# Prologue of an adaLN transformer block: x behind the first modulation block, a semaphore per block, the cast of wv on ScalarE, low parts behind high parts

## The chip, the cores and the metric

The kernel runs on one core of one Trainium2 chip. The metric is the device time of one execution in microseconds (us), median over runs; less is better.

## What is computed

x has shape (2, 1024, 512). The parts of the reference that the prologue begins are these:

```python
mod = (_silu(L0_c) @ L0_wmod).reshape(L0_c.shape[0], 6, 1, -1)
sa, ca, ga, sb, cb, gb = (mod[:, 0], mod[:, 1], mod[:, 2], mod[:, 3], mod[:, 4], mod[:, 5])
h = _layernorm(x, axis=-1) * (1 + ca) + sa
x = x + ga * _L0_attn_ref(h, ...)
h = _layernorm(x, axis=-1) * (1 + cb) + sb
x = x + gb * _L0_ffn_ref(h, ...)
```

Attention has 16 heads of 32 with q, k and v as products of h with Wqkv; the feed-forward part is a mixture of 32 experts (4 of them per token) with a shared expert. The prologue computes the modulation, h (transposed) and v; attention and the rest come behind it.

## The kernel before

`prologue` (L194) is one block of five engine programs, and `attention` (L483) is a later block: a barrier lies between them. All tokens (2 x 1024) are 16 tiles of 128 rows, in GROUPS = 4 groups of 4 tiles. Products are made accurate by splitting an operand in a rounded high part and the low part that is left (`wv_h`, `wv_l`; `hth`, `htl`), so a value product of one tile and one slice k of 128 of the 512 inputs is three matmuls: high by high, high by low, low by high. A tile has 12 of them, a group 48.

What each engine does, in program order:

- **SyncE** (L266) issues all loads on one queue: c, then for k = 0 to 3 the first third of the modulation weights (`wm`, two blocks of 512 columns each, L269) and x tile k (L271) in turn, then all of wv (L272). Behind these come x tiles 4 to 15 (L279), each held until the xhat of four tiles earlier is written, since `x_sb` has four places; ahead of tiles 8 and 12 two blocks of the rest of wmod (L277), held until TensorE has used the place.
- **VectorE** (L405): silu of c; for a group the statistics of each tile (BN_STATS, BN_AGGR), variance plus epsilon (`veps`), and, when GpSimd has raised it to -0.5 (`rstd`), xhat of the four tiles (L429). Then the two rows of the first modulation result out of PSUM (L462), and, when TensorE has turned them into columns, `mod_t` (L465, L467). In the loop, the layer norm of the next group comes first (L471), in group 0 with `low_wv` (L457) between its variance and its xhat, and the four low parts of this group's h (L476) after it.
- **TensorE** (L320): modulation with blocks 0 to 3 (L328), columns of the rows (L339), transposes of group 0 (L350, 16), then for each group the transposes of the next group, the value products of this one (L366), and in groups 0 and 1 half of the rest of the modulation. `s_wm` is one semaphore for each half of `wm`, and blocks 0 and 1 (2 and 3) share one: TensorE waits for both to land.
- **ScalarE** (L377): exp for silu; then per k `hmod` and `hth` (L395, L397), both from the transposed tile with the columns as scale and bias, and one copy of a value tile of the group before (L386).
- **GpSimd** (L292): constants, `rstd` per group (L305), the cast of wv to its high part (L315) behind `rstd` of group 0, and the split of the first wqk (L309, L311).

The order of value tile 0 of group 0 is guarded by `s_wvs` (both parts of wv) and `s_modc` (its bank is that of the modulation rows), and every k of a group's first tile by `s_hh` and `s_hl`, the semaphores of high and low parts.

Of the kernel before, what the change touches and what calls it, by code (L numbers as in the profile page):

```python
# [20 lines left out]
ALU = mybir.AluOpType  # L21
ACT = mybir.ActivationFunctionType
AX = mybir.AxisListType
F32 = mybir.dt.float32
# [169 lines left out]
def prologue(nc, x, wqk, wv, c, wmod, mod_rows, xe_d, ident, hth, htl, v_all, wqk_h, wqk_l):  # L194
# [3 lines left out]
    with ExitStack() as ctx:  # L198
# [34 lines left out]
        s_c = sem("c_loaded")  # L233
        s_wm = [sem("wmod_loaded0"), sem("wmod_loaded1")]
# [59 lines left out]
        def _(eng):  # L294
# [19 lines left out]
            eng.wait_ge(s_wv, 16)  # L314
            eng.tensor_copy(wv_h[:], wv_raw[:]).then_inc(s_wvs, 1)  # L315
# [6 lines left out]
        def _(eng):  # L322
            def modulation(bank, count, buffer, counts, tiles):
                for k in tiles:
                    eng.wait_ge(s_wm[buffer(k)[0]], counts[k])
# [11 lines left out]
            for s in range(2):  # L337
                for k in range(KT):
                    mm = eng.transpose(ps_modt[s][:, k * B:(k + 1) * B],  # L339
                                       rows[32 * s:32 * s + B, 0, k * P:(k + 1) * P],  # L340
                                       ident[32 * s:32 * s + B, 32 * s:32 * s + B])
            mm.then_inc(s_modt, 1)
# [11 lines left out]
            def values(g):  # L354
                for n in range(4):
# [15 lines left out]
            for g in range(GROUPS):  # L371
                if g + 1 < GROUPS:
                    transposes(g + 1)
                values(g)
                if g < 2:
                    modulation(ps_rest, 4, lambda k: (k % 2, 0), (48, 48, 64, 64), (2 * g, 2 * g + 1))
# [28 lines left out]
        def _(eng):  # L405
# [8 lines left out]
            def layer_norm(g, between=None):  # L414
                ge(eng, s_xh, 4 * g)
                for n in range(4):
                    eng.wait_ge(s_x[n], 16 * (g + 1))
# [1698 lines left out]
```

## Time and profile before

| | us |
|---|---|
| median of 3 runs | 1300.95 |
| lowest, highest | 1297.89, 1301.26 |
| the profiled execution | 1299.95 |
| its span | 1298.2 |
| TensorE busy in the span | 1227.5 (95%) |
| VectorE busy | 742.9 (57%) |
| ScalarE busy | 535.0 (41%) |
| GpSimd busy | 530.6 (41%) |

The span is what the profiler saw between the first and the last event; the device time lies around it. The mean granted clock of TensorE over the span is 0.965 of full speed. The prologue is the first 86 us of the span. PE is TensorE's matmul, PEld its weight load, DVE VectorE, ACT ScalarE, POOL GpSimd, SP SyncE.

### The profile page before, as it was taken

The page shows a single profiled execution, that of the slowest core. Times are in us where ns is not written, and L with a number is a line of the kernel's source. Part 1 is how long each engine was busy: PE and PEld are TensorE (multiplying, and loading weights), DVE is VectorE, ACT ScalarE, POOL GpSimd, SP SyncE. Part 2 cuts the span into 40 slices and gives each one's busy share as a digit, 9 for nine tenths or more (in the row PEclk, how much of TensorE's full clock was granted, in tenths as well). Part 3 has the DMA queues.
Part 4 walks back from the last instruction along what each step waited for, and adds up shares of the span by engine and source line. Part 5 has one row for each costly group of instructions (what it writes and reads, how often), then busy time and mean ns, then how long its engine had stood idle before and what let it go on. Part 6 is the DMA issues. An engine that isn't in the chain of part 4 may idle for free. (4 is left out here: it accounts for less than half of the span.)

```text
span 1298.2 us, 17340 instructions
## 1 busy us (share of the span) xinstructions
PE 1227.5 (95%) x6120; PEld 762.8 (59%) x6120; DVE 742.9 (57%) x1367; ACT 535.0 (41%) x916; POOL 530.6 (41%) x343
## 2 busy tenths in 40 slices
PE   3998999999999999999978999999999989999896
PEld 2774555554555555554336888776666555567675
DVE  5537666666666666667756877752221322227786
ACT  2530455555555555556634644422222122222341
POOL 2131456666666666657640354460000000027670
PEclk8995999999999999999987999999999999999899
DMA  6614223223333222223324673419888788946540
GB/s 248 228 43 105 60 67 75 71 71 75 75 75 72 70 67 62 55 53 84 103 82 146 203 259 120 178 35 374 341 332 333 282 309 333 351 140 198 176 158 33
DMA packets 78174, 199.31 MB, mean 154 GB/s; under 512 B 22759, under 2 KB 31591, under 8 KB 73225
## 3 DMA queue, kind: packets, MB, share of 16 engines
q1 hardware_dynamic: 67464, 188.72, 44.0%
q0 software_dynamic: 10624, 9.50, 2.5%
q8 instruction: 49, 0.80, 0.3%
q14 instruction: 37, 0.30, 0.1%
HBM read 156.63 MB, written 41.16 MB: 152 GB/s over the span
## 5 line engine op out<-in xcount | busy, mean ns | idle before, releaser
L766 POOL TENSOR_TENSOR acc<-probs 128x1024 f32<-128x1024 f32 x126 | 298.4, 2388 | 189.3 <-PE ps_o L860 186.1
L976 DVE TENSOR_REDUCE mx<-ps_s 128x1 f32<-128x512 f32 x512 | 317.2, 683 | 89.2 <-PE ps_s L812 87.7
L951 ACT ACTIVATE probs<-ps_t 128x512 f32<-128x512 f32 x512 | 271.3, 599 | 143.5 <-PE ps_t L830 126.6
L812 PE MATMUL ps_s<-stack 96*128 96x512 f32 x512 | 220.6, 453 | 5.2 <-issue 3.9
L830 PE MATMUL ps_t<-stack 98*128 98x512 f32 x512 | 206.7, 414 | 3.1 <-ACT probs L951 3.1
L812 PEld LDWEIGHTS ps_s<-stack 96*128 96x128 f32 x512 | 98.1, 196 | 102.4 <-DVE mx L976 62.4
L830 PEld LDWEIGHTS ps_t<-stack 98*128 98x128 f32 x512 | 96.3, 190 | 69.8 <-ACT probs L951 41.3
L841 PE MATMUL ps_o<-probs,v_all 128*32 128x512 f32 x1024 | 136.4, 605 | 0.0
L1481 POOL MEMSET e_gu<- 128x4096 f32 x1 | 3.5, 3521 | 259.3 <-PE ps_b L1610 259.3
L2059 DVE TENSOR_TENSOR gu<-sil,ps_up 128x512 f32<-128x512 f32 x44 | 30.1, 685 | 130.0 <-PE ps_up L1572 107.0
L1468 POOL DMA_INDIRECT xe_d<-h,slot_i x64 | 72.0, 1125 | 59.9 <-DVE slot_i L1907 42.5
L1773 ACT ACTIVATE gu_h<-gu 128x512 fp32r<-128x512 f32 x44 | 27.8, 631 | 153.0 <-DVE gu L2059 153.0
L1489 POOL DMA_INDIRECT e_gu<-ye_d,slots x64 | 74.1, 1158 | 34.6 <-issue 19.3
L1572 PE MATMUL ps_gate<-h2h,ws_h 128*128 128x512 f32 x176 | 73.4, 417 | 8.1 <-DVE ws_l L1914 6.0
L1586 PE MATMUL ps_acc<-ws_h,gu_h 128*128 128x512 f32 x176 | 72.0, 409 | 5.0 <-DVE part L1949 5.0
L967 DVE TENSOR_TENSOR part<-ps_s,part 128x512 fp32r<-128x512 f32 x32 | 22.0, 691 | 89.1 <-ACT part L924 89.1
L1572 PE MATMUL ps_up<-h2h,ws_h 128*128 128x512 f32 x176 | 71.7, 407 | 0.0
L1914 DVE TENSOR_TENSOR ws_l<-ws_raw,ws_h 128x1536 fp32r<-128x1536 f32 x35 | 61.4, 1755 | 16.9 <-ACT ws_h L1706 16.9
L1572 PE MATMUL ps_gate<-h2l,ws_h 128*128 128x512 f32 x176 | 70.6, 401 | 0.0
L1572 PE MATMUL ps_gate<-h2h,ws_l 128*128 128x512 f32 x176 | 70.4, 400 | 0.0
L1572 PE MATMUL ps_up<-h2h,ws_l 128*128 128x512 f32 x176 | 69.3, 394 | 0.0
L1586 PE MATMUL ps_acc<-ws_l,gu_h 128*128 128x512 f32 x176 | 69.3, 394 | 0.0
(246 smaller groups left out, 1999.8 us busy)
## 6 DMA issues: line engine op xcount, KB each, us to landing
e_gu<-in_wgu SPq DMA_DIRECT2D x16, 2816.0 KB, 9.8
ws_raw<-in_wsh SPq DMA_DIRECT2D x35, 768.0 KB, 6.2
stack<-part SPq DMA_DIRECT2D x184, 128.0 KB, 2.3
e_da<-in_wd_a SPq DMA_DIRECT2D x16, 1024.0 KB, 6.0
e_db<-in_wd_b SPq DMA_DIRECT2D x16, 384.0 KB, 7.5
x_sb<-in_x SPq DMA_DIRECT2D x16, 256.0 KB, 4.3
wm<-in_wmod SPq DMA_DIRECT2D x4, 1024.0 KB, 6.8
xe_d<-zero SPq DMA_DIRECT2D x16, 256.0 KB, 8.8
```

The costliest lines, as they stand in the source:

```text
L766: eng.tensor_tensor(acc[:, hd, :], old, new, ALU.add).then_inc(s_add[hd], 1)
L812: eng.matmul(bank(what), stack[0:STACK, u % SLOTS3, hd, qt * P:(qt + 1) * P], stack[0:STACK, u % SLOTS3, 2 + hd, cc * HALF:(cc + 1) * HALF ...
L830: eng.matmul(ps_t[tile % BANKS][:], stack[:, u % SLOTS3, 2 + hd, kt * P:(kt + 1) * P], stack[:, u % SLOTS3, hd, cc * HALF:(cc + 1) * HALF] ...
L841: mm = eng.matmul(ps_o[HN * g:HN * (g + 1), 0, :], v_all[:, QT * (u // NI) + kt, head:head + HN], probs[:, (QT * u + kt) % RING, hd, cc * ...
L951: eng.activation(probs[:, (QT * u + kt) % RING, hd, cc * HALF:(cc + 1) * HALF], ps_t[tile % BANKS][:], ACT.Exp, scale=SCALE).then_inc(s_ex, 1)
L976: eng.tensor_reduce(mx[:, u % 2, at, cc:cc + 1], bank(("S", u, m)), AX.X, ALU.max)\
L1468: eng.indirect_dma_start(out=xe_d, out_offset=index, in_=h2[:, q, r], in_offset=None, bounds_check=SLOTS - 1, oob_is_err=False).then_inc(s ...
L1489: eng.indirect_dma_start(out=got[t % GOT][k], out_offset=None, in_=ye_d, in_offset=bass.IndirectOffsetOnAxis(ap=slots[:, t, k:k + 1], axis=0),
L1572: mm = eng.matmul(bank[:], w[:, SLOT[n], col:col + P], h[:, k, c * HALF:(c + 1) * HALF], start=(k == 0 and m == 0), stop=(k == KT - 1 and ...
L1586: mm = eng.matmul(acc[q][:], g[:, n % 2, q * P:(q + 1) * P], w[:, SLOT[n], 2 * D:3 * D], start=(j == 0 and m == 0), stop=(j == FT - 1 and ...
L1914: eng.tensor_tensor(w_l[:, SLOT[n]], w_raw[:, i % 2], w_h[:, SLOT[n]].bitcast(F32), ALU.subtract).then_inc(s_ws, 1)
L2059: eng.tensor_tensor(gu[:], sil[:], ps_u[:], ALU.mult).then_inc(s_gu, 1)
```

## The change

SyncE loads the four first tiles of x directly behind the first block of wmod, and blocks 1 to 3 behind these. Each of the four blocks has a semaphore of its own (`s_wf`), and `s_wm` counts only the later blocks. The cast of wv moves from GpSimd to ScalarE, behind its exp. TensorE turns the rows into columns between tiles 1 and 2 of the transposes of group 0, and does value tile 0 before the transposes of group 1 instead of after them. VectorE's order up to xhat of group 1 is written out: statistics of tile 4, mod_t, statistics of tile 5, `low_wv`, and then low parts 0 and 1 each followed by the statistics of a tile, veps, low parts 2 and 3, and xhat last. Groups 1 to 3 keep their order.

```diff
@@ sync
             for k in range(KT):
                 eng.dma_start(wm[:, k // 2, (k % 2) * 2 * D:(k % 2 + 1) * 2 * D], wm_t[k][:, 0:2 * D])\
-                    .then_inc(s_wm[k // 2], 16)
-                eng.dma_start(x_sb[:, k], x_t[k]).then_inc(s_x[k], 16)
+                    .then_inc(s_wf[k], 16)
+                if k == 0:
+                    for n in range(4):
+                        eng.dma_start(x_sb[:, n], x_t[n]).then_inc(s_x[n], 16)
             eng.dma_start(wv_raw[:], wv).then_inc(s_wv, 16)
@@ gpsimd
             rsqrt(0)
-            eng.wait_ge(s_wv, 16)
-            eng.tensor_copy(wv_h[:], wv_raw[:]).then_inc(s_wvs, 1)
             rsqrt(1)
@@ tensor
-            modulation(ps_first, 2, lambda k: (k // 2, (k % 2) * 2 * D), (32, 32, 32, 32), range(KT))
-
-            eng.wait_ge(s_rows, 1)
+            modulation(ps_first, 2, lambda k: (k // 2, (k % 2) * 2 * D), lambda k: (s_wf[k], 16), range(KT))
+
             eng.wait_ge(s_id, 2)
...
+            def columns():
+                eng.wait_ge(s_rows, 1)
...
             def transposes(g):
                 for n in range(4):
+                    if g == 0 and n == 2:
+                        columns()
                     eng.wait_ge(s_xh, 4 * g + n + 1)
...
             transposes(0)
             for g in range(GROUPS):
+                if g == 0:
+                    values(g, range(1))
                 if g + 1 < GROUPS:
                     transposes(g + 1)
-                values(g)
+                values(g, range(1 if g == 0 else 0, 4))
@@ scalar
             eng.activation(c_e[:], c_sb[:], ACT.Exp, scale=-1.0).then_inc(s_e, 1)
+            eng.wait_ge(s_wv, 16)
+            eng.activation(wv_h[:], wv_raw[:], ACT.Copy).then_inc(s_wvs, 1)
             eng.wait_ge(s_modc, 2)
@@ vector
-            layer_norm(0)
+            for n in range(4):
+                moments(0, n)
+            variance()
+            normalise(0)
             eng.wait_ge(s_modk, KT)
...
+            eng.wait_ge(s_xh, 4)
+            moments(1, 0)
             eng.wait_ge(s_modt, 1)
...
+            moments(1, 1)
+            low_wv()
 
             for g in range(GROUPS):
+                if g == 0:
+                    low_part(0, 0)
+                    moments(1, 2)
+                    low_part(0, 1)
+                    moments(1, 3)
+                    variance()
+                    low_part(0, 2)
+                    low_part(0, 3)
+                    normalise(1)
+                    continue
```

`moments`, `variance` and `normalise` are the three pieces of the old `layer_norm`, and `low_part` is the body of the old loop over k, with their instructions and waits unchanged.

On VectorE, from xhat of group 0 to the first statistics of group 2 (`wv_l` is the low part of wv, `htl` a low part of h), there stood before:

```order
L429 TENSOR_SCALAR xhat<-x_sb,mv,rstd 128x512 x4
L462 COPY rows<-pro_bank 2x512 x2
L465 COPY mod_t<-pro_bank 128x8
L467 TENSOR_SCALAR mod_t<-pro_bank 128x8
L418 BN_STATS stats<-x_sb 128x6
...
L422 TENSOR_SCALAR veps<-mv 128x4
L457 TENSOR_TENSOR wv_l<-wv_raw,wv_h 128x2048
L429 TENSOR_SCALAR xhat<-x_sb,mv,rstd 128x512 x4
L476 TENSOR_TENSOR htl<-hmod,hth 128x512 x4
L418 BN_STATS stats<-x_sb 128x6
```

and with the change, at the same place:

```order
L482 COPY rows<-pro_bank 2x512 x2
L426 BN_STATS stats<-x_sb 128x6
L428 BN_AGGR mv<-stats 128x2
L487 COPY mod_t<-pro_bank 128x8
...
L474 TENSOR_TENSOR wv_l<-wv_raw,wv_h 128x2048
L445 TENSOR_TENSOR htl<-hmod,hth 128x512
...
L445 TENSOR_TENSOR htl<-hmod,hth 128x512
...
L432 TENSOR_SCALAR veps<-mv 128x4
L445 TENSOR_TENSOR htl<-hmod,hth 128x512 x2
L439 TENSOR_SCALAR xhat<-x_sb,mv,rstd 128x512 x4
L426 BN_STATS stats<-x_sb 128x6
```

One tile's statistics now stand ahead of mod_t, and xhat of group 1 stands behind the four low parts of group 0 instead of ahead of them.

On TensorE, from the first modulation to the first value products, before:

```order
L328 MATMUL pro_bank<-wm,c_silu 2x512 x8
L339 MATMUL pro_bank<-ident,rows 128x2 x8
L350 MATMUL pro_bank<-ident,xhat 128x128 x32
L366 MATMUL pro_bank<-wv_h,hth 128x512
L366 MATMUL pro_bank<-wv_l,hth 128x512
```

and with the change:

```order
L329 MATMUL pro_bank<-wm,c_silu 2x512 x8
L355 MATMUL pro_bank<-ident,xhat 128x128 x8
L342 MATMUL pro_bank<-ident,rows 128x2 x8
L355 MATMUL pro_bank<-ident,xhat 128x128 x8
L371 MATMUL pro_bank<-wv_h,hth 128x512
...
L371 MATMUL pro_bank<-wv_h,htl 128x512
L355 MATMUL pro_bank<-ident,xhat 128x128 x16
L371 MATMUL pro_bank<-wv_h,hth 128x512
```

Eight transposes have moved ahead of the columns, and 12 value products (tile 0) ahead of the 16 transposes of group 1; no instruction is added or removed.

## Rows read from the trace of the kernel before

**Rows 1.** Chain that ended last, in order of time (start us, us, what): its first piece.

```profile
675.82 1.65 PE ps_acc L1506 x3
```

**Rows 2.** Windows: window us, busy us (count) by engine, PEclk, DMA share, GB/s.

```profile
20.00:28.00 8.00, 4.20 (x24) 3.79 (x24) 6.50 (x13) 3.14 (x5) 2.62 (x1) 0.50 0.94 354
...
105.00:110.00 5.00, 5.00 (x9) 2.37 (x9) 5.00 (x9) 0.00 (x0) 0.84 (x1) 0.50 0.65 146
...
140.00:160.00 20.00, 19.93 (x107) 9.85 (x105) 14.21 (x26) 11.03 (x21) 9.46 (x4) 1.00 0.33 78
```

**Rows 3.** Timeline (start us, us, instruction [idle before <-releaser]), TensorE from 44 us.

```profile
44.15 0.40 PE L366 MATMUL pro_bank<-wv_h,htl 128*128 128x512 f32 x1
...
46.31 1.97 PE L350 MATMUL pro_bank<-ident,xhat 128*128 128x128 f32 x16
...
85.18 0.40 PE L366 MATMUL pro_bank<-wv_h,htl 128*128 128x512 f32 x1
86.51 0.47 PE L799 MATMUL ps_s<-hth,wqk_h 128*128 128x512 f32 x1 [0.94 <-PEq L198]
```

**Rows 4.** Timeline, all engines, 19 to 34 us.

```profile
19.12 1.37 DVE L462 COPY rows<-pro_bank 2x512 f32<-2x512 f32 x2
...
21.08 3.68 PE L350 MATMUL pro_bank<-ident,xhat 128*128 128x128 f32 x16
21.20 0.17 DVE L465 COPY mod_t<-pro_bank 128x8 f32<-128x8 f32 x1 [0.71 <-PE pro_bank L339]
...
24.86 0.78 ACT L395 ACTIVATE hmod<-pro_bank,mod_t 128x512 f32<-128x512 f32 x1 [22.23 <-PE pro_bank L350]
...
25.21 2.28 DVE L457 TENSOR_TENSOR wv_l<-wv_raw,wv_h 128x2048 fp32r<-128x2048 f32 x1
...
26.19 0.78 ACT L395 ACTIVATE hmod<-pro_bank,mod_t 128x512 f32<-128x512 f32 x1
...
28.40 1.91 DVE L429 TENSOR_SCALAR xhat<-x_sb,mv,rstd 128x512 f32<-128x512 f32 x4 [0.91 <-POOL rstd L305]
...
30.23 2.48 DVE L476 TENSOR_TENSOR htl<-hmod,hth 128x512 fp32r<-128x512 f32 x4
...
30.37 3.03 PE L350 MATMUL pro_bank<-ident,xhat 128*128 128x128 f32 x13 [0.47 <-ACT hth L397]
...
33.05 0.58 PE L366 MATMUL pro_bank<-wv_h,hth 128*128 128x512 f32 x1
...
33.47 0.40 PE L366 MATMUL pro_bank<-wv_l,hth 128*128 128x512 f32 x1
```

**Rows 5.** Timeline, 8 to 20 us.

```profile
8.77 3.58 PE L328 MATMUL pro_bank<-wm,c_silu 128*2 128x512 f32 x8 [8.77 <-DMA wm<-in_wmod]
9.40 0.69 DVE L418 BATCH_NORM_STATS2 stats<-x_sb 128x6 f32<-128x512 f32 x1 [2.83 <-DMA x_sb<-in_x]
...
12.58 1.96 PE L328 MATMUL pro_bank<-wm,c_silu 128*2 128x512 f32 x8 [0.23 <-DMA wm<-in_wmod]
...
13.29 0.69 DVE L418 BATCH_NORM_STATS2 stats<-x_sb 128x6 f32<-128x512 f32 x1 [1.03 <-DMA x_sb<-in_x]
...
14.23 0.17 DVE L422 TENSOR_SCALAR veps<-mv 128x4 f32<-128x4 f32 x1
...
15.64 3.56 DVE L429 TENSOR_SCALAR xhat<-x_sb,mv,rstd 128x512 f32<-128x512 f32 x4 [1.24 <-POOL rstd L305]
```

**Rows 6.** DMA view of 0 to 80 us: rate in 40 slices of 2 us.

```profile
GB/s 2 240 355 340 408 452 287 16 0 147 298 374 414 332 14 293 314 42 12 0 0 0 0 188 406 414 270 299 404 408 404 407 406 75 0 0 12 0 0 0
```

**Rows 7.** Instructions by line or tile: count, ns min/median/max, first and last start.

```profile
L328 PE MATMUL pro_bank<-wm,c_silu x8: 1010/1057/1061, 8.8 to 11.3; 128*2 128x512 f32 x8
...
L328 PE MATMUL pro_bank<-wm,c_silu x8: 592/592/674, 12.6 to 13.9; 128*2 128x512 f32 x8
...
L305 POOL TENSOR_TENSOR rstd<-veps,mhalf x4: 1007/1028/2982, 14.6 to 58.8; 128x4 f32<-128x4 f32 x4
...
L429 DVE TENSOR_SCALAR xhat<-x_sb,mv,rstd x16: 532/540/2189, 15.6 to 61.2; 128x512 f32<-128x512 f32 x16
...
L1706 ACT ACTIVATE ws_h<-ws_raw x35: 1468/1487/1502, 683.2 to 1270.1; 128x1536 fp32r<-128x1536 f32 x35
```

**Rows 8.** Loads of x (the x_sb tile's view).

```profile
DMA to landing us min/median/max: 2.6/4.3/8.7
```

More of the change, by code:

```diff
@@ L233, in prologue @@
         s_c = sem("c_loaded")
+        s_wf = [sem(f"wmod_first_loaded{k}") for k in range(KT)]
         s_wm = [sem("wmod_loaded0"), sem("wmod_loaded1")]
@@ L322, in _, with modulation @@
         def _(eng):
-            def modulation(bank, count, buffer, counts, tiles):
+            def modulation(bank, count, buffer, loaded, tiles):
                 for k in tiles:
-                    eng.wait_ge(s_wm[buffer(k)[0]], counts[k])
+                    eng.wait_ge(*loaded(k))
                     for n in range(count):
@@ L332, in _ @@
             eng.wait_ge(s_silu, 3)
[L333 to L335 removed]
+            modulation(ps_first, 2, lambda k: (k // 2, (k % 2) * 2 * D), lambda k: (s_wf[k], 16), range(KT))
             eng.wait_ge(s_id, 2)
[L337 to L342, printed above, removed]
+            def columns():
+                eng.wait_ge(s_rows, 1)
+                for s in range(2):
+                    for k in range(KT):
+                        mm = eng.transpose(ps_modt[s][:, k * B:(k + 1) * B],
+                                           rows[32 * s:32 * s + B, 0, k * P:(k + 1) * P],
+                                           ident[32 * s:32 * s + B, 32 * s:32 * s + B])
+                mm.then_inc(s_modt, 1)
             def transposes(g):
                 for n in range(4):
+                    if g == 0 and n == 2:
+                        columns()
                     eng.wait_ge(s_xh, 4 * g + n + 1)
@@ L352, in transposes, with values @@
                     mm.then_inc(s_tr, 1)
-            def values(g):
-                for n in range(4):
+            def values(g, tiles):
+                for n in tiles:
                     t = 4 * g + n
@@ L430, in layer_norm, with low_part @@
                                       ALU.subtract, ALU.mult).then_inc(s_xh, 1)
+            def low_part(g, k):
+                n = KT * g + k
+                eng.wait_ge(s_hh, n + 1)
+                eng.tensor_tensor(htl[:, k, g * HALF:(g + 1) * HALF], hmod[:, k],
+                                  hth[:, k, g * HALF:(g + 1) * HALF].bitcast(F32), ALU.subtract)\
+                    .then_inc(s_hl, 1)
             def rows_out():
@@ L468, in _ @@
                               1.0, None, ALU.add).then_inc(s_modc, 1)
+            moments(1, 1)
+            low_wv()
             for g in range(GROUPS):
-                if g + 1 < GROUPS:
-                    layer_norm(g + 1, low_wv if g == 0 else None)
-                for k in range(KT):
-                    n = KT * g + k
-                    eng.wait_ge(s_hh, n + 1)
-                    eng.tensor_tensor(htl[:, k, g * HALF:(g + 1) * HALF], hmod[:, k],
-                                      hth[:, k, g * HALF:(g + 1) * HALF].bitcast(F32), ALU.subtract)\
-                        .then_inc(s_hl, 1)
+                if g == 0:
[8 more added lines that the diff above has]
+                    continue
+                if g + 1 < GROUPS:
+                    eng.wait_ge(s_xh, 4 * (g + 1))
+                    for n in range(4):
+                        moments(g + 1, n)
+                    variance()
+                    normalise(g + 1)
+                for k in range(KT):
+                    low_part(g, k)
                 if g == 2:
```

21 lines of the change are left out of this document (10 added, 11 removed).

## The prediction

> **What bounds the kernel now.** I read the views from the whole to the part. On the page TensorE is the busiest engine by far. The chain that ended last has its first piece only at 675.82 us, so it says nothing of the prologue [rows 1]. The windows answer for it: once attention runs, TensorE is busy for 19.93 of 20 us (140 to 160) [rows 2]. From there a microsecond that TensorE gains in the prologue shifts everything behind it: attention starts behind a barrier, 0.9 us after TensorE's last value product (the last starts at 85.18 and takes 0.40, attention's first at 86.51) [rows 3], and all its loads are issued behind that barrier too.
>
> Inside the prologue TensorE has no hole from 30.37 on: transposes of group 1, the 48 value products of group 0 from 33.05 to 44.15, modulation, transposes of group 2 from 46.31, and so on to 85.18 [rows 3, 4]. Before 30.37 it mostly waits. So the question is when the value products can flow, and how many are then left.
>
> The chain in front of that point, in order of time [rows 4, 5]: the blocks of x and wmod arrive alternately, VectorE's BN_STATS start as each x block lands, the second at 9.40 and the fourth at 13.29; veps at 14.23, rstd on GpSimd, xhat from 15.64 for 3.56 us. TensorE had finished the modulation at 14.5, but VectorE copies its rows only behind the four xhat, at 19.12. Then the columns, mod_t at 21.20, transposes 21.08 to 24.76, ScalarE's first hmod at 24.86, VectorE's low part of wv 25.21, xhat of group 1 at 28.40 behind its rstd, most transposes of group 1 only from 30.37, for hth, value products at 33.05.
>
> **1. Order of the loads.** By their shapes each x block is 256 KB, each first wmod block 512 KB, wv 1024 KB, all on SP's one queue, which moves 355, 340, 408 and 452 GB/s in the four slices from 4 to 12 us and next to nothing after 14 [rows 6]. I therefore read arrival as a function of the place in the queue. Before, x1 and x3 end at 1536 and 3072 KB (c left out) and are used at 9.40 and 13.29 [rows 5]: 2.53 us per 1024 KB. In the new order wmod 0 ends at 512 KB, x3 at 1536, wmod 1 at 2048, wmod 2 at 2560, wmod 3 at 3072, wv at 4096 as before. That gives x3 at 9.4, wmod 1 at 10.7, wmod 2 at 12.0, wmod 3 at 13.3. The statistics gain 3.9 us; the last wmod block comes 0.7 us later than the 12.58 at which TensorE started on blocks 2 and 3.
>
> **2. xhat of group 0.** From x3's BN_STATS to xhat it took 2.35 us (13.29 to 15.64), so it starts at 11.75. The wv cast no longer runs on GpSimd beside it. The first xhat beside that cast took 2189 ns where the median is 540 [rows 7], and four of them took 1.91 us in group 1 [rows 4]. I take 1.95 us: done at 13.7 instead of 19.2.
>
> **3. Modulation and rows.** One semaphore per block lets TensorE do block 0 at about 5.7, which nobody waits for. Blocks 1 to 3 run from 10.7. The first two blocks took 3.58 us for both, the next two 1.96 us [rows 5]; a matmul of the first has 1057 ns, one of the next 592 [rows 7], which is the 1.2 GHz level against 2.4. TensorE worked 3.6 us before that changed. After the hole between 7.5 and 10.7 I take blocks 1 and 2 at the slow pace and block 3 at the fast one: 10.7 + 3.58 + 0.98 = 15.3 (bounds: 14.3, all fast behind the landing at 13.3; 16.1, all slow). VectorE is idle by then and copies the rows in 1.37 us: 16.65.
>
> **4. mod_t and ScalarE's start.** Here VectorE now has the statistics of x block 4 between the rows and mod_t. It may be asked for once the first xhat is done, now at about 12.3, behind wv, so it ends at 4352 KB, by the same slope at 16.5. The statistics of one block take 0.94 us (13.29 to 14.23): 17.6. Columns need 0.7 us after the rows (20.49 to 21.20): 17.35, so mod_t runs at 17.6 and is done at 17.9. Tiles 0 and 1 have been transposed before the columns, tiles 2 and 3 take 1.0 to 1.8 us more (half of 1.97 or of 3.68) [rows 3, 4]: ScalarE starts between 18.2 and 19.1, against 24.86. Its new job, the wv cast, has 2048 elements; the nearest row is 1487 ns for 1536 [rows 7], so 2.0 us by proportion, from 15.7 to 17.7: hidden, by 0.5 us at least. If that cover is missing it delays hmod one for one, but VectorE's queue (next step) hides another microsecond and more.
>
> **5. VectorE's queue until xhat of group 1.** This decides. From 17.9: statistics of block 5 (0.94), wv_l (2.28), then low part and statistics twice (2 x (0.62 + 0.94); four low parts took 2.48), veps 0.15, low parts 2 and 3 (1.25). That gives 21.1, 24.25, 24.4 and 25.65. ScalarE's pairs of hmod and hth start every 1.33 us (24.86, 26.19) with 0.78 an instruction, so hth 0 is there 1.44 us after its start and hth 3 at 24.6 at the latest; they hold nothing up. rstd of group 1 can start at 24.6 on GpSimd, beside two low parts. Beside wv_l the same instruction took 2982 ns and so ended almost 0.9 us after it (xhat starts at 28.40, wv_l was done at 27.49), and 1028 in the median [rows 7]; I take it as held until 25.65 and done at 26.65. xhat then starts at 26.7 (before 28.40), the first is done at 27.25. Unheld, it would be 25.7.
>
> **6. TensorE.** Value tile 0 is now ahead of the transposes of group 1: 12 products, three per k as low parts come (21.7, 23.3, 25.0, 25.7). The last three end at 27.0 at the slow pace (0.42 from the first product at 33.05 to the next), so the transposes lose nothing and start at 27.3. In the trace 16 transposes took 3.68 us at a granted clock of 0.50, and 1.97 in a stretch at full rate [rows 2 to 4]. TensorE was idle from 14.5 and the clock was down by 20; the products ran at the fast pace from 33.5 on, after transposes since 30.37. Here it is nearly idle from about 18.5 to 25. From these rows alone the fast pace is possible if the four short bursts keep the clock up, and would gain 1.7 us more. The Trainium skill, "TensorE: Matmul & The Clock Gate", section "Why this matters for your kernels", asks for continuous work to reach the high rate and warns that holes between bursts lose it; by that the transposes are slow and the sum stands as below. I take 3.68 us: value products flow again at **31.0**.
>
> **The sum.** Value products resume at 31.0 instead of 33.05: 2.05 us. Twelve of the 48 are done by then, and they went at (44.15 - 33.05) / 47 = 0.236 us each: 2.8 us. Together 4.9 us less. Behind that point I look for a new wait and find none. Modulation's 2 MB behind x block 7 is asked for at about 14 and 15.3 and is over near 22 at the rates above. x blocks 8 to 11 are asked for from 27.2 and an x block is 4.3 us on the way in the median [rows 8], so they are there at 31.5, ten microseconds before TensorE would transpose group 2 (46.31 less 4.9). ScalarE's hth of group 1 follows copies of tile results that also move up. Group 3's x comes behind wmod blocks that wait for a TensorE step, so it shifts with TensorE. The wv cast leaves GpSimd, which nobody else wanted at that time.
>
> The profiled execution took 1299.95 us outside and 1298.2 in span; it lies 1.0 below the median of the runs, 1300.95. Its sum would be 1295.05; against the median, **1296.0 us**. About 0.3% (3.9 us) is what a measurement of this kernel can tell from no change, so a "faster" needs 1297.05 or less.
>
> **The rivals.**
>
> *A wait in the place of the old one (1297.1 to 1300.3, say 1298.5).* VectorE's program order is now tight. If x block 4 lands later than 17.0, mod_t, all later statistics and low parts wait behind its statistics. The longest way of an x block in the trace is 8.7 us [rows 8]; from 12.3 that is 21.0 at worst, so the statistics end at 21.9 instead of 17.6, and 0.6 us of the gain is left. For it: one queue, and wv in front. Against: the slope puts it at 16.5, and the queue empties at 14.
>
> *The gain is given back or was hidden (about 1301).* The chain does not show the prologue, and the clock moves later (0.50 in 105 to 110) [rows 2], in stretches that depend on when TensorE pauses. A shift by 5 us need not survive. Also the change does not do what it says if wmod 3 is the real gate: everything hangs on it and it is no earlier. Against: TensorE is full from 140 on.
>
> *Earlier on both points (1293.2).* rstd unheld (1.0) and the transposes fast (1.7): gain 7.6 us.
>
> *Slower: TensorE's clock stays down (1312).* The change takes TensorE's first dense work apart: bursts of three products with 1.5 us between them, then transposes paced by xhat. In the trace there is a stretch where TensorE counts as busy for 5.00 of 5 us and is still granted 0.50 [rows 2]. A value product then costs 0.42 instead of 0.236, 0.19 more. After 26 products the gain of 4.9 is gone, after 46 the kernel is slower by 0.3%, and if it lasts through groups 0 and 1 (36 + 48 products) it is 16 us, less 4.9: 1312. The section of the Trainium skill named above speaks for this danger. Against: in that stretch TensorE waits for VectorE before each tile, while here 36 products follow without any wait, as at 33 us, where the clock rose within a product.
>
> **How the numbers follow.** Forecast (gain over 3.9 and up to 6.5 us) 0.58; earlier on both points 0.08; wait in its place 0.20; given back 0.08; clock 0.06. Faster 0.66, same 0.28, slower 0.06. Range 1292.5 to 1300.0: the lower end is the gain of 7.6 with a microsecond of scatter between runs (1297.89 to 1301.26), the upper end takes in nearly all of the wait case, and leaves out the clock case and half of "given back".
>
> **What would show it.** Right: BN_STATS of x3 near 9.4, xhat near 11.8 with no 2189 ns in it, rows copied near 15.3, hmod near 18.2 to 19.1, xhat of group 1 near 26.7, 12 value products before 27, value products without a hole from 31, barrier near 80.6. Wrong: x block 4's statistics starting after 18, value tile 1 later than 33, a granted clock of 0.50 beyond 34, or a prologue 4.9 us shorter in a kernel that is not.

## The result

| | us |
|---|---|
| before, median of 9 runs | 1299.92 (1295.33 to 1301.26) |
| changed, median of 9 runs | 1291.12 (1287.74 to 1294.97) |
| ratio | 0.9938, 95% interval 0.9924 to 0.9952 |
| changed, the profiled execution and its span | 1289.19, 1287.1 |
| mean granted clock in the span, before and changed | 0.965, 0.973 |

The kernel became faster, by 8.8 us (0.7%) in the medians. The forecast was 4.9 us, a time of 1296.0, and the measured 1291.12 lies below its range, which began at 1292.5. The same two programs run again gave 1291.5 against 1298.62, ratio 0.9957 (0.9942 to 0.9972), so the gain is 7 to 9 us in the medians. A ratio here is an estimate from all runs, not the quotient of two medians.

The first number to read in the profile after is the start of attention, because the code behind it is the same:

```profile
79.07 0.47 PE L833 MATMUL ps_s<-hth,wqk_h 128*128 128x512 f32 x1 [0.94 <-PEq L198]
```

It stood at 86.51 [rows 3]: the prologue is 7.44 us shorter. The two spans differ by 11.1 us; the other 3.7 us lie behind this point, and a section below deals with them.

The timeline of the changed kernel, all engines, answers to [rows 4, 5]:

```profile
5.11 1.87 PE L329 MATMUL pro_bank<-wm,c_silu 128*2 128x512 f32 x4 [5.11 <-DMA wm<-in_wmod]
...
8.81 0.69 DVE L426 BATCH_NORM_STATS2 stats<-x_sb 128x6 f32<-128x512 f32 x1
...
9.70 4.63 PE L329 MATMUL pro_bank<-wm,c_silu 128*2 128x512 f32 x12 [2.71 <-DMA wm<-in_wmod]
...
11.16 1.92 DVE L439 TENSOR_SCALAR xhat<-x_sb,mv,rstd 128x512 f32<-128x512 f32 x4 [1.24 <-POOL rstd L308]
...
14.38 1.37 DVE L482 COPY rows<-pro_bank 2x512 f32<-2x512 f32 x2 [1.30 <-PE pro_bank L329]
14.66 1.91 ACT L391 ACTIVATE wv_h<-wv_raw 128x2048 fp32r<-128x2048 f32 x1 [11.99 <-DMA wv_raw<-in_wv]
15.78 0.69 DVE L426 BATCH_NORM_STATS2 stats<-x_sb 128x6 f32<-128x512 f32 x1
...
16.73 0.17 DVE L487 COPY mod_t<-pro_bank 128x8 f32<-128x8 f32 x1
...
17.35 0.78 ACT L405 ACTIVATE hmod<-pro_bank,mod_t 128x512 f32<-128x512 f32 x1 [0.77 <-PE pro_bank L355]
...
20.86 0.77 PE L371 MATMUL pro_bank<-wv_h,hth 128*128 128x512 f32 x1 [3.61 <-DVE htl L445]
...
23.11 0.17 DVE L432 TENSOR_SCALAR veps<-mv 128x4 f32<-128x4 f32 x1
23.19 1.29 DVE L445 TENSOR_TENSOR htl<-hmod,hth 128x512 fp32r<-128x512 f32 x2
23.37 1.38 POOL L308 TENSOR_TENSOR rstd<-veps,mhalf 128x4 f32<-128x4 f32 x1 [12.24 <-DVE veps L432]
...
24.78 1.92 DVE L439 TENSOR_SCALAR xhat<-x_sb,mv,rstd 128x512 f32<-128x512 f32 x4 [0.30 <-POOL rstd L308]
...
26.72 2.14 PE L355 MATMUL pro_bank<-ident,xhat 128*128 128x128 f32 x16
...
28.61 0.48 PE L371 MATMUL pro_bank<-wv_h,hth 128*128 128x512 f32 x1
```

x tile 3's statistics no longer wait for a load (no bracket: VectorE's own statistics of the tiles ahead of it set the time), the first xhat is as short as the others, the statistics of x tile 4 at 15.78 find their tile there, and the rows wait for TensorE instead of TensorE's result waiting behind xhat. Value tile 1 starts at 28.61, with 36 products of group 0 left, against 33.05 with 48. From there on TensorE's program runs as forecast: 37.15 for the modulation behind group 0, against 44.48 before, 7.33 apart.

The windows of the changed kernel show the clock in that stretch (columns as in [rows 2]):

```profile
14.00:20.00 6.00, 2.79 (x26) 2.04 (x24) 5.44 (x9) 4.56 (x5) 0.00 (x0) 1.00 1.00 362
20.00:24.00 4.00, 3.14 (x6) 1.68 (x7) 3.86 (x10) 2.82 (x5) 0.63 (x1) 0.54 0.49 205
24.00:26.00 2.00, 2.00 (x6) 1.61 (x6) 1.70 (x4) 0.00 (x0) 0.75 (x1) 0.50 0.00 0
26.00:30.00 4.00, 4.00 (x25) 3.48 (x24) 2.45 (x6) 1.10 (x2) 0.00 (x0) 0.85 0.86 282
```

Value tile 0 ran at the 1.2 GHz level (0.54 and 0.50), and the rate came back just behind the start of the 16 transposes at 26.72 (0.50 in 26.5 to 27, 0.91 in 27 to 28); they took 2.14 us.

### The profile page after: what moved, and what is told of

Same layout as the page of the kernel before. It is cut to its first block and busy times, and to the rows that moved or that the text cites. A ratio compares the mean times of both kernels' runs of the same rounds, so it can differ in the third digit from the quotient of the medians.

```text
span 1287.1 us, 17340 instructions
## 1 busy us (share of the span) xinstructions
PE 1222.4 (95%) x6120; PEld 757.4 (59%) x6120; DVE 741.7 (58%) x1367; ACT 536.9 (42%) x917; POOL 526.9 (41%) x342
## 5 line engine op out<-in xcount | busy, mean ns | idle before, releaser
L1620 PE MATMUL ps_acc<-ws_h,gu_l 128*128 128x512 f32 x176 | 69.3, 394 | 0.0
```

Of the source, the lines that this page charges most:

```text
L1620: mm = eng.matmul(acc[q][:], g[:, n % 2, q * P:(q + 1) * P], w[:, SLOT[n], 2 * D:3 * D], start=(j == 0 and m == 0), stop=(j == FT - 1 and ...
```

## The experiments

Each kernel is the changed one with one edit, unless said otherwise. "Start" is the start of attention's first matmul in its profile. The experiments ran in four groups, each on another chip and with the kernel before beside it; its medians were 1297.23 (e1 to e4), 1297.88 (e5 to e8), 1298.62 (e9 to e12) and 1297.06 (e13 to e15). Between groups, compare ratios and not medians. A start is that of one profiled execution, and two executions of one kernel differ in it by up to 1.7 us (first two rows).

| | start | median | ratio to before (95%) |
|---|---|---|---|
| before, e10 again | 86.51, 84.84 | 1298.28 (e10) | 1.0007 (0.9992 to 1.0021) |
| changed, e9 again | 79.07, 78.16 | 1291.12, 1291.5 | 0.9938, 0.9957 |
| e1 order of loads undone | 80.16 | 1290.41 | 0.9958 (0.9942 to 0.9974) |
| e2 cast undone | 78.24 | 1288.91 | 0.9943 (0.9924 to 0.9961) |
| e3 tile 0 undone | 82.42 | 1295.95 | 0.9994 (0.9978 to 1.0009) |
| e4 both orders undone | 80.55 | 1293.57 | 0.9978 (0.9962 to 0.9994) |
| e5 shared semaphores | 80.61 | 1292.55 | 0.9956 (0.9942 to 0.9971) |
| e6 filling, 30 | 77.88 | 1289.07 | 0.9945 (0.9925 to 0.9965) |
| e7 32 matmuls of delay | 85.75 | 1298.67 | 1.0017 (1.0002 to 1.0032) |
| e8 before, loads alone | 82.20 | 1293.47 | 0.9969 (0.9955 to 0.9983) |
| e11 filling, 12 + 12 + 30 | 78.20 | 1287.32 | 0.9921 (0.9906 to 0.9936) |
| e12 tile 0 undone, filled | 81.52 | 1290.02 | 0.9932 (0.9912 to 0.9951) |
| e13 low parts joined | 81.24 | 1291.48 | 0.9960 (0.9941 to 0.9978) |
| e14 filling, 12 + 12 | 79.56 | 1291.4 | 0.9958 (0.9939 to 0.9976) |
| e15 e11, mod_t first | 77.51 | 1288.24 | 0.9930 (0.9904 to 0.9956) |

### One part undone

**e1**, the loads in the old order:

```diff
-                if k == 0:
-                    for n in range(4):
-                        eng.dma_start(x_sb[:, n], x_t[n]).then_inc(s_x[n], 16)
+                eng.dma_start(x_sb[:, k], x_t[k]).then_inc(s_x[k], 16)
```

> The changed kernel with only the order of the loads put back (x tiles and wmod blocks in turn; the semaphores stay one per block). Theory A (the loads carry a large part of the gain, through the arrival of the fourth x tile): its BN_STATS go back from 8.81 to 13.3, xhat of group 0 starts at 15.6 and, without the cast beside it, ends at 17.5 instead of 13.1; x tile 4 can only be asked for at 16.2 and is used at about 19, so mod_t moves from 16.73 to about 20, and attention's first matmul from 79.07 to 82 to 83. Median 3 to 4 us above the changed kernel. Theory B (the gate is the last wmod block, which comes at the same place in either order): attention's first matmul within 0.5 us of 79.07 and no change of the median.

Neither fitted. Its VectorE timeline:

```profile
11.84 0.69 DVE L424 BATCH_NORM_STATS2 stats<-x_sb 128x6 f32<-128x512 f32 x1 [1.02 <-DMA x_sb<-in_x]
...
14.20 1.92 DVE L437 TENSOR_SCALAR xhat<-x_sb,mv,rstd 128x512 f32<-128x512 f32 x4 [1.24 <-POOL rstd L306]
16.03 1.37 DVE L480 COPY rows<-pro_bank 2x512 f32<-2x512 f32 x2
17.59 0.69 DVE L424 BATCH_NORM_STATS2 stats<-x_sb 128x6 f32<-128x512 f32 x1 [0.19 <-DMA x_sb<-in_x]
```

In this execution the fourth x tile was there at 11.84, not 13.29. mod_t came at 18.53 instead of 16.73, 1.8 us late, xhat of group 1 at 26.59 instead of 24.78, but attention only 1.1 us later, since TensorE's rate rose three products before the transposes here (the products from 27.25 on took 0.48 and 0.39 us, not 0.63) and they took 1.91 us. With all else new, the old order of the loads starts attention 1.1 to 2.0 us later than the two profiles of the changed kernel. The device time does not show it: the ratio 0.9958 is that of the changed kernel run again (0.9957), as theory B had it.

**e2**, the cast back on GpSimd behind rstd of group 0:

> The changed kernel with only the cast of wv put back on GpSimd, behind rstd of group 0. Theory A (the cast costs only where it runs beside an xhat): wv lands at 14.7, when xhat of group 0 has been done since 13.1, so nothing is beside it, wv_l still starts at 17.8, and attention's first matmul stays within 0.3 us of 79.07; median unchanged within 1 us. Theory B (moving the cast is worth what it cost before, 2189 against 540 ns): 1.6 us later.

Theory A in substance: 78.24 is 0.8 from 79.07 and not within 0.3, but it lies within the changed kernel's own 78.16 to 79.07, and not 1.6 later. Where wv lands after xhat of group 0 is done, the cast is in nobody's way on either engine.

**e3**, value tile 0 behind the transposes of group 1 again (`values(g, range(4))` for every group):

> The changed kernel with only TensorE's order put back: value tile 0 behind the transposes of group 1. VectorE keeps the new order. Theory A (doing tile 0 early gains its 12 products, and TensorE's clock with them): TensorE is idle from 17.2 to 25.3, transposes at 1.2 GHz take 3.7 us until 29.0, 48 products follow; attention's first matmul at 82 to 83, 3 to 4 us later than 79.07. Theory B (12 products in the hole are worth only their time at full pace, 2.8 us): the transposes run as fast as now, values from 27.3, attention's first matmul at 80.6.

Theory A. TensorE's timeline:

```profile
26.08 3.34 PE L355 MATMUL pro_bank<-ident,xhat 128*128 128x128 f32 x16 [8.14 <-DVE xhat L437]
29.18 0.48 PE L371 MATMUL pro_bank<-wv_h,hth 128*128 128x512 f32 x1
```

The transposes are slow (3.34 us), though xhat came nearly as in the changed kernel (25.48; 24.78 and, in e9, 25.14), and 48 products follow: 82.42. In the device time nothing of the gain can be seen (0.9994, 0.9978 to 1.0009), though attention still starts 2.4 to 4.1 us before that of the kernel before; e12 comes back to this.

**e4**, both orders undone:

> The changed kernel with VectorE's and TensorE's orders of groups 0 and 1 put back (statistics of group 1 together behind mod_t, wv_l, xhat of group 1, then the four low parts; value tile 0 behind the transposes); new are only the loads, the semaphores, the cast on ScalarE and the columns between the transposes. Theory A (the orders are worth about a third): xhat of group 1 at about 23.6, transposes to 27.5, low parts done at 28, 48 products from 27.5, attention's first matmul at 81. Theory B (the orders are worth most): 83 or later. Theory C (the loads alone do it): 79 to 80.

Start 80.55, nearest to theory A's 81; theory B (83 or later) is out, and theory C (79 to 80) missed by about as much as A. xhat of group 1 came at 23.34, sooner than in the changed kernel, since the low parts are behind it; the 16 transposes at 23.94 were slow (3.49 us). VectorE's new order pays only together with TensorE's: with TensorE's alone undone (e3) the kernel starts attention 1.9 us later than with both undone, and its median is 2.4 us higher.

**e5**, `s_wf[k // 2]` and a wait for 32:

> The changed kernel with one semaphore for wmod blocks 0 and 1 and one for 2 and 3, as before; the new order of the loads stays. TensorE then starts when block 1 lands (9.7) with block 0 still to do. Theory A (a semaphore per block takes one block off the path): 1.8 us for block 0 at the slow pace behind 9.7, part of it given back by an earlier rise of the clock: rows copied 0.9 to 1.5 us later than 14.38, attention's first matmul at 79.6 to 80.6. Theory B (no effect, since block 3 ends the chain at 12.2): 79.1.

```profile
9.76 6.18 PE L329 MATMUL pro_bank<-wm,c_silu 128*2 128x512 f32 x16 [9.76 <-DMA wm<-in_wmod]
```

Block 0 now runs behind 9.76 and all four take 6.18 us against 4.63 for three. Rows at 15.99 instead of 14.38, start 80.61: 1.5 us later than the first profile of the changed kernel, theory A at its upper edge. The ratio (0.9956) is again that of the changed kernel run again, so the device time does not show the semaphores' part either.

**e8**, the kernel before with the new order of the loads alone:

> The kernel before with only the order of the loads changed (x tiles 0 to 3 behind the first wmod block; semaphores shared, cast on GpSimd, both orders old). x tile 3's BN_STATS at 8.8, rstd at 10.1, xhat from 11.2 to 13.1, before the cast starts at 14.7. Rows at about 15.3 (block 0 waits for block 1), mod_t at 17.1, ScalarE at 20.9 at the latest since the transposes stand behind the columns. Theory A (the loads take 3.5 to 4 us off the path): attention's first matmul at 82.5 to 83. Theory B (an arrival gained is lost at the next wait, VectorE's queue up to xhat of group 1): 85 or later.

Theory A, 0.3 us below its range: 82.20, which is 4.3 us below the first profile of the kernel before and 2.6 below the second; the ratio is 0.9969 (0.3%). xhat ran 11.02 to 12.94 and the cast on GpSimd began at 14.55, so the new order of the loads alone already takes the cast off xhat's back. That is why e2 found nothing left.

### TensorE's rate

**e6**, 30 transposes of the identity into the unused bank of `ps_rest` in TensorE's hole ahead of tile 0:

```diff
                 if g == 0:
+                    for _ in range(30):
+                        eng.transpose(ps_rest[:, 0:P], ident[:], ident[:])
                     values(g, range(1))
```

> The changed kernel with 30 more transposes of the identity into an unused bank, in TensorE's hole from 17.2 to 20.8, about 3.45 us of work at full pace. Theory A (the clock costs: the 12 products of tile 0 run at 1.2 GHz, 0.43 each, and end at 26.72 instead of 1.2 us after the last low part): the clock stays up, the products of a low part take 0.7 us, tile 0 ends at 25.2, transposes wait for xhat only and end at about 27.2, values from 27.2 instead of 28.61; attention's first matmul 1.2 to 1.6 us earlier, at 77.5 to 77.9. Theory B (the clock goes down all the same, or VectorE is the gate): no gain, and up to 1 us of loss where the added work ends late.

Theory A. TensorE's timeline and a window:

```profile
16.59 3.44 PE L379 MATMUL pro_bank<-ident 128*128 128x128 f32 x30
20.96 0.47 PE L371 MATMUL pro_bank<-wv_h,hth 128*128 128x512 f32 x1 [0.93 <-DVE htl L447]
21.27 0.39 PE L371 MATMUL pro_bank<-wv_l,hth 128*128 128x512 f32 x1
...
25.60 1.91 PE L355 MATMUL pro_bank<-ident,xhat 128*128 128x128 f32 x16
27.27 0.48 PE L371 MATMUL pro_bank<-wv_h,hth 128*128 128x512 f32 x1
```

```profile
20.00:24.00 4.00, 1.91 (x7) 0.97 (x6) 3.86 (x10) 2.57 (x4) 0.53 (x1) 1.00 0.48 201
```

The clock stays at 1.00, the last product starts at 25.37, and tile 1 starts at 27.27 instead of 28.61. What that is worth varies: in the changed kernel run again (e9) the rate rose by itself inside tile 0 (granted clock 0.63 in 20 to 24, 0.89 in 24 to 26), tile 1 started at 27.55 and attention at 78.16, only 0.3 us behind e6. The ratio, 0.9945, can't be told from the changed kernel's.

**e12**, e3 with 68 such transposes ahead of the transposes of group 1:

> Value tile 0 behind the transposes of group 1 again, but TensorE's hole from 17.2 to 25.3 is filled with 68 transposes of the identity (7.8 us at full rate). This takes the clock out of the comparison. Theory A (tile 0's place is worth its 12 products, and in the run without filling the slow transposes cost 1.4 us more): transposes of group 1 from about 25.5 at full rate and paced by xhat until 27.4, 48 products from there, attention's first matmul at 80.6 to 81.0, against 82.42 without filling and 77.88 for tile 0 early with filling (12 x 0.233 = 2.8 apart). Theory B (the clock does not depend on the filling): 82.4.

The transposes took 2.02 us from 25.27, so the filling works here too. In the profile tile 0's place is then worth the 12 products: tile 0 starts at 27.05, tile 1 of e6 at 27.27. The start was 81.52 and not 80.8, because of a wait of 0.83 us ahead of the transposes of group 3 that none of the other profiles has:

```profile
55.99 2.03 PE L355 MATMUL pro_bank<-ident,xhat 128*128 128x128 f32 x16 [0.83 <-DVE xhat L439]
```

Group 3's x tiles stand behind 2 MB of wmod, and VectorE waited for the first of them until 49.71; in the changed kernel it was 46.94, with a TensorE that was 1.2 us ahead (group 2's transposes at 38.98 and 40.21). That is the next wait in line: in the changed kernel xhat of group 3 started at 52.59 and its transposes at 53.86.

The device time of e12 does not follow its start. Its median, 1290.02 (4 runs), is not above the 1291.5 of the changed kernel beside it, which starts attention 3.4 us sooner. Against e3, which lacks only the filling, the ratio falls from 0.9994 to 0.9932, about 8 us, for a start 0.9 us sooner, and these two intervals don't meet. So filling this hole brought several microseconds that the start of attention in the profiles does not show, and with the hole filled no run shows in the device time that tile 0's place is worth its 2.8 us. Where those microseconds lie is open; the one profile of each kernel can't tell.

**e11**, fillings of 12 ahead of and 12 behind modulation block 0, and the 30:

> The changed kernel with transposes of the identity into an unused bank in three holes of TensorE: 12 before the first modulation block, 12 behind it, and 30 before value tile 0. Theory A (TensorE's rate decides twice, in modulation blocks 1 to 3, which took 4.63 us from 9.70 at 1.2 GHz, and in value tile 0): blocks 1 to 3 end 1.0 us after block 3 lands, rows are copied at 13.3 instead of 14.38, mod_t at 15.8, xhat of group 1 at 23.8, and attention's first matmul at 76.3 to 77.3, against 79.07 of the changed kernel and 77.88 with the 30 alone. Median 2 us or more below the changed kernel. Theory B (ScalarE's cast, which ends at 16.6, or arrivals take over as the gate): no earlier than 77.9.

```profile
13.43 1.38 DVE L492 COPY rows<-pro_bank 2x512 f32<-2x512 f32 x2 [0.25 <-PE pro_bank L329]
...
15.96 0.69 DVE L436 BATCH_NORM_STATS2 stats<-x_sb 128x6 f32<-128x512 f32 x1 [1.15 <-DMA x_sb<-in_x]
...
16.90 0.17 DVE L497 COPY mod_t<-pro_bank 128x8 f32<-128x8 f32 x1
```

The rows come at 13.43 as theory A had it, but then x tile 4 ends a wait of 1.15 us ahead of mod_t, and the start is 78.20: theory B in the profile. This is my first rival at its place, only with the rows a microsecond sooner. The median, 1287.32 over 6 runs, is nevertheless the lowest of all, 4.2 below the changed kernel beside it, and its six runs lie within 3.1 us where the seven of the changed kernel span 9.2.

**e14**, the 12 + 12 alone:

> The changed kernel with the 12 and 12 filling transposes around the first modulation block alone, not the 30 ahead of value tile 0. Theory A (two separate effects: early filling frees the rows a microsecond sooner but x tile 4 at 16.0 then gates mod_t, and only the filling of the later hole makes tile 0 and the transposes of group 1 fast in every execution): rows at 13.4, mod_t at 16.7 to 17, tile 0 partly at 1.2 GHz, attention's first matmul at 78 to 79, median 1290 to 1292. Theory B (the low median of the kernel with all fillings, 1287.3, comes from the early ones): median 1287 to 1288.5.

Theory A: rows at 13.18, tile 0 slow (0.63 a product), start 79.56 (half a microsecond outside), median 1291.4. mod_t came at 17.25, 0.25 outside too, as x tile 4 ended a wait of 1.75 us at 16.30. The early filling alone brings nothing, and the 30 alone (e6, 0.9945) are not shown to bring the low median either: whether it needs all the fillings is open.

**e15**, e11 with mod_t ahead of the statistics of x tile 4:

> The kernel with all fillings, and mod_t ahead of the statistics of x tile 4 on VectorE, so that mod_t no longer waits for that load. Theory A (with the rows early, tile 4's arrival at 16.0 is the gate of VectorE's whole queue, so mod_t comes at 15.5 instead of 16.9 but wv_l and everything behind it only 0.2 us sooner, ScalarE being held by its cast until 16.7 as well): attention's first matmul at 77.8 to 78.2, median as with all fillings, 1286.5 to 1288. Theory B (mod_t was the gate): a microsecond or more earlier, 77.2 or less.

mod_t at 15.32, start 77.51: between the two theories, 0.7 us before e11. But x tile 4 was used at 15.55 in this execution, without a wait, 0.4 sooner than in e11, which may be half of the difference. The ratios of e11 and e15 (0.9921 and 0.9930) can't be told apart.

All profiles together say when the 16 transposes of group 1 are fast. With tile 0 ahead of them and no filling in front of it (changed, e1, e2, e5, e7, e9, e13, e14) they took 1.91 to 2.14 us in seven of eight and 3.51 in one (e13). With tile 0 behind them and no filling they were slow in all five (3.34 to 3.67 in e3, e4 and e8; 2.67 and 3.03 for the last 13 in the two of the kernel before). With the hole filled they took 1.91 to 2.02 in all four (e6, e11, e12, e15).

### rstd beside VectorE

**e13**, low parts 2 and 3 in one instruction:

```diff
-                    low_part(0, 2)
-                    low_part(0, 3)
+                    eng.wait_ge(s_hh, KT)
+                    eng.tensor_tensor(htl[:, 2:4, 0:HALF], hmod[:, 2:4],
+                                      hth[:, 2:4, 0:HALF].bitcast(F32), ALU.subtract).then_inc(s_hl, 2)
```

> The changed kernel with low parts 2 and 3 of group 0 made by one VectorE instruction of 128x1024 instead of two of 128x512; same work. Theory A (rstd on GpSimd is held by the one VectorE instruction that it starts beside, and ends 0.9 us after that one: beside wv_l 27.49 and 28.36, beside low part 2 at 23.83 and 24.75): it is now held to the end of the joined instruction, its duration goes from 1.38 to 2.0 us or more, and xhat of group 1 starts 0.5 to 0.7 us later against veps (1.67 us behind veps before, 2.2 or more now). Theory B (it is held for a fixed time, or not by these instructions at all): 1.38 us as before.

Theory A:

```profile
23.37 0.17 DVE L432 TENSOR_SCALAR veps<-mv 128x4 f32<-128x4 f32 x1
23.45 1.22 DVE L502 TENSOR_TENSOR htl<-hmod,hth 128x1024 fp32r<-128x1024 f32 x1
25.58 1.92 DVE L439 TENSOR_SCALAR xhat<-x_sb,mv,rstd 128x512 f32<-128x512 f32 x4 [0.91 <-POOL rstd L308]
```

```profile
23.62 1.92 POOL L308 TENSOR_TENSOR rstd<-veps,mhalf 128x4 f32<-128x4 f32 x1 [12.21 <-DVE veps L432]
```

rstd ends at 25.54, 0.87 behind the joined instruction (24.67). It had ended 0.87 behind wv_l in the kernel before, at 28.36 with wv_l done at 27.49 [rows 4]:

```profile
25.38 2.98 POOL L305 TENSOR_TENSOR rstd<-veps,mhalf 128x4 f32<-128x4 f32 x1 [7.83 <-DVE veps L422]
```

and 0.88 behind the first of the two low parts in the changed kernel (23.87 and 24.75). From veps to xhat it is 2.21 us against 1.67. The start of attention, 81.24, is late for another reason: the transposes of group 1 were slow in this execution (below).

### What lies behind the prologue

**e7**, 32 matmuls more at the end of TensorE's prologue:

> The changed kernel with 32 more matmuls (0.23 us each, 7.4 us) at the end of TensorE's prologue, so that attention's first matmul is where it was before the change, at 86.5. The rest of the program is that of either kernel. Theory A (the prologue is worth its own 7.4 us, and what the medians show beyond it, 1.4 us, is scatter of the clock's rises later on): the median is that of the kernel before within 1.5 us, 7 to 8.5 above the changed kernel. Theory B (the changed kernel gains later as well, by something it leaves behind): the median stays 2 us or more below the kernel before.

Theory A: start 85.75, between the 84.84 and 86.51 of the kernel before; median 1298.67, ratio to the kernel before 1.0017. With the prologue as long as before, nothing of the gain is left.

**e9 and e10**, both kernels once more:

> The changed kernel once more, beside the others of this job. Theory A (the code behind attention's first matmul is the same in every kernel here and its duration scatters, 1204.7 to 1216.9 us so far, so one pair of profiles says little of the whole time): attention's first matmul at 78 to 80, from there to the end again somewhere between 1204 and 1217, median 7 to 9.5 us below the kernel before. Theory B (the 3.7 us that the first pair of profiles showed behind the prologue belong to the change): from attention's first matmul to the end at most 1209 us.

> The kernel before once more. In the kernel with only the old order of the loads the fourth x tile was used at 11.84, not at 13.29 as in the first profile of the kernel before. Theory A (the first profile caught slow arrivals, the usual start of attention is earlier): BN_STATS of x tile 3 at 11.8 to 12.5, attention's first matmul at 84.5 to 85.5. Theory B (it is typical): 13.3 and 86.5. Either way rstd of group 1 takes 2.98 us beside wv_l.

e9: start 78.16, span 1283.9, so 1205.7 from there to the end; e10: 84.84 and 1294.9, 1210.1. Over the 17 profiles of this study that remainder goes from 1204.7 (e5) to 1216.9 (e8), with the same instructions in it; the first pair had 1211.7 and 1208.0. Theory B's bound of 1209 held for both profiles of the changed kernel (1208.0, 1205.7), but e7, whose prologue does the same, has 1210.9, and its median tells the same: what lies behind the prologue scatters by twelve microseconds, and the change moves nothing there that these runs can show.

The scatter goes with the granted clock. From 960 to 1000 us behind the start of attention the longest remainder (e8) and the shortest (e5) have

```profile
1042.00:1082.00 40.00, 35.58 (x170) 20.69 (x168) 8.37 (x12) 8.27 (x12) 0.00 (x0) 0.91 0.87 313
1041.00:1081.00 40.00, 38.90 (x198) 23.03 (x198) 10.02 (x13) 10.06 (x15) 0.00 (x0) 1.00 0.95 368
```

and from 560 to 640 us the clock was 0.85 against 0.89. TensorE also did fewer matmuls in the first of these stretches (170 against 198). Whether the lower clock is the cause of the longer time or goes along with some other delay is not shown.

e10's fourth x tile came at 12.10, theory A's range, and attention at 84.84:

```profile
12.10 0.69 DVE L418 BATCH_NORM_STATS2 stats<-x_sb 128x6 f32<-128x512 f32 x1 [1.03 <-DMA x_sb<-in_x]
84.84 0.47 PE L799 MATMUL ps_s<-hth,wqk_h 128*128 128x512 f32 x1 [0.94 <-PEq L198]
```

So the first profile of the kernel before had late loads, worth 1.7 us. Second profile against second profile the prologue gains 6.7 us, first against first 7.4.

## Why the prediction was wrong

The mechanism held: TensorE's flow of value products is what counts, it moves with xhat of group 1 and with tile 0, and in the profiles everything behind it in the prologue moves as a block. The terms were mis-sized. The forecast gain was too small by 2.4 us at value tile 1 (31.0 forecast, 28.61 measured), above all because the transposes of group 1 were priced at 3.68 us and took 2.14. Of the 4.9 us between 1296.0 and 1291.12 the rest is one microsecond of the base and 1.4 us that lie within the scatter of the runs.

- *Step 1, loads.* Place in the queue was a good clock: x tile 3 at 8.81 (9.4), wmod block 1 at 9.70 (10.7), x tile 4 by 15.78 (16.5). They were 0.6 to 1.0 us sooner because the row that the slope was hung on was late: the old order gave 13.29 in the profile that I read, but 12.10 (e10) and 11.84 (e1) for the same tile. Counted from e10 (8.24 for x tile 1, 12.10 for x tile 3) wmod block 1 comes at 9.5. x tile 3 was no reading of a load at all: its statistics stand 0.94 us behind those of tile 2, with no wait.
- *Step 2, xhat.* 1.92 us (1.95).
- *Step 3, modulation.* Blocks 1 to 3 took 4.63 us (4.56), with the slow and the fast rate about where I had put them. That the slow rate is the 1.2 GHz level I read from the durations alone: the granted clock stands at 1.00 for these stretches in both profiles (8.7 to 12.3 before, 9.7 to 14.3 changed), and no row settles why. With filling around block 0 (e11, e14) each of the blocks 1 to 3 took 1.03 us, where block 0 of the changed kernel took 1.87. e5 gives the semaphore 1.5 us of the start.
- *Step 4, mod_t and the cast.* 16.73 (17.6), from steps 1 and 3. The cast took 1.91 us (2.0) and was hidden by 0.8. The wait for x tile 4 did not come in the two profiles of the changed kernel. It did in e7's, whose program is the same up to there (0.79 us, statistics at 16.04), and in e11, e14 and e1.
- *Step 5, VectorE's queue.* veps at 23.11 (24.4), as the queue started sooner. **rstd was mis-sized:** I held it to the end of both low parts. It is held by the one instruction that it starts beside, and veps to xhat took 1.67 us instead of 2.3. Together xhat started at 24.78 (26.7).
- *Step 6, TensorE's rate, the step that failed.* I took 3.68 us for the transposes of group 1 and they took 2.14. The working called tile 0 "bursts of three products with 1.5 us between them" and let TensorE be nearly idle until they end. At the slow rate three products take 1.3 us of every 1.55, so TensorE was busy for 3.14 of 4 us (20 to 24) and for all of 24 to 26, and the rate rose at the first transposes, in e9 even inside tile 0. Part of that came back: at the slow rate the last products ran until 26.72, 1.3 us longer than xhat needed. The balance is +1.9 from xhat (1.3 of it from the earlier queue, 0.6 from rstd), -1.3 from the slow products, +1.8 from the faster transposes.
- *The rule of the Trainium skill*, "TensorE: Matmul & The Clock Gate", section "Why this matters for your kernels" (continuous work for the high rate, holes lose it), agrees with the runs: the hole in front of tile 0 cost the rate (0.54 in 20 to 24, 1.00 in e6 where it was filled). I applied it to the wrong stretch, since tile 0 is nearly continuous work. Nor is the outcome the same in each execution, so 3.68 was a possible value and not the usual one (one of eight profiles with tile 0 early and no filling in front of it). e13, whose tile 0 ran from 21.11 much like the changed kernel's, had slow transposes after it:

```profile
27.52 3.51 PE L355 MATMUL pro_bank<-ident,xhat 128*128 128x128 f32 x16
```

- *The rivals.* The case "earlier on both points" (gain 7.6, time 1293.2) came nearest, 2.1 us above the median, and had been given 0.08 of the chance: it was read as two lucky points where the first was a rule that wv_l's row could have shown (end of wv_l plus 0.9), and the second the usual case. That its gain of 7.6 is so near the 7.4 of the first two profiles is in part luck, since 1.7 us of these are the late loads of the kernel before. The slower rival, a clock that stays down through groups 0 and 1, showed in no profile of the 17. The wait for x tile 4 decided nothing in the changed kernel's two profiles. "Given back" is refuted by e7: a delay of 7.4 us of work costs it all.
- *The base.* The prediction counted from 1300.95, the median of 3 runs, while the median of 9 was 1299.92 and later ones 1297 to 1298.6. A microsecond of the miss in the absolute time is that. The profile under it was a slow one as well: against e10 the gain in the prologue is 6.7 us.

What stays open is why e11's runs lie lower and closer together than the changed kernel's while the start of attention in their profiles is the same, and why e12's lie low though its start is late. That the filling makes tile 0 and the transposes fast in every execution would explain 0.2 to 1.3 of e11's 4.2 us, by the 28.61 and 27.55 against 27.34 and 27.27 seen; the rest is not explained.

e11 beats both kernels: its ratio to the kernel before is 0.9921, where the changed kernel beside it has 0.9957, and the intervals don't meet. e15 (0.9930) and e12 (0.9932) beat the kernel before; their intervals overlap with those of the changed kernel.

## What to carry to other kernels

A piece of dense work that is moved into a hole of TensorE can gain twice, its own time and the rate at which the work behind it runs. Price the moved work at the slow rate, since that is how it starts behind a hole. The second gain is not certain: here it came in seven profiles of eight. Price each part of a reordering by what is still in its way in the new order: the cast lengthened four xhat by 1.6 us in the old order and nothing in the new one, and VectorE's new order paid only with TensorE's. Where identical code scatters by twelve microseconds in the profile, compare the start of that code first, and then check it against the medians: e3 and e12 start it 0.9 us apart and differ by 8 us in time.

## What the runs showed of the hardware

- The GpSimd tensor_tensor that makes rstd, started beside a VectorE tensor_tensor, ended 0.87 to 0.88 us after that one instruction, though VectorE went straight on to the next: it took 2.98 us beside one of 2.28, 1.92 beside one of 1.22, 1.38 beside the first of two of 0.68, and 1.01 to 1.05 alone. VectorE's two low parts took 1.29 us together, hardly more than half of the 2.48 of four in the kernel before.
- Transposes of the identity into an unused bank, 3.44 us of them in a hole, kept the granted clock at 1.00 (20 to 24 us, e6) where it had gone to 0.54, and products behind took 0.39 us instead of 0.63.
- Loads in the same order came up to 1.45 us apart between executions (x tile 3 at 13.29, 12.10 and 11.84).
- The same instructions behind the prologue took 1204.7 to 1216.9 us over 17 profiles, and the longest had the lower granted clock (0.91 against 1.00 in one stretch of 40 us).
